# Moving two score steps between the last value products, and storing the halves of each down scale row adjacent in DRAM

## The diff under test

The scores of steps 0 and 1 are placed after the second and third quarter of the last value product (its fourth quarter comes behind them), each with its late maximum unit. The turning of the first group's maxima and their placing (turn_maxima, place_rows) come one value product earlier, and the gates are turned to rows and kept earlier. ScalarE copies the last values only after the exponentials of step 1. Step 1 writes its exponentials in the third slot of prob, as the second still holds the weights of the values. Step 0's products wait for all value tiles but the last. In DRAM the two halves of a down scale row lie side by side ([11, 2, 512] in place of [2, 5632]); they are split on 11 partitions of 1,024 elements in place of 128 of 88, in the place of gab, whose load moves behind the first four packed pieces.

```diff
--- before.py
+++ after.py
@@ -90,6 +90,8 @@
     LAG = 2
     SLOTS = 3
     ROWS_AT = PLACES - 1
+    SLOT_OF = [(0, 2, 1)[u % SLOTS] for u in range(len(STEPS))]
+    SOON = 2
     SB_BANKS = 4
 
     NGU, NDN = KT * GU_PIECES, IT
@@ -110,7 +112,6 @@
     HIGH_OUT_AT = range(3, 3 + KT)
     LOW_OUT_AT = range(4, 4 + KT)
     GAB_AT = PLACES - 1
-    DSC = IT * D // P
     GU_UNITS = [(n, s, kp) for n in range(IT) for s in range(2) for kp in range(KT // 2)]
     GU_BANKS = 4
     WARM_UP, STAY_WARM = 28, 10
@@ -188,6 +189,7 @@
         x1 = at("x1", "parts", 0, [P, RT, D])
         gate_rows = at("gate_rows", "parts", 4096, [P, 2, D])
         gab = at("gab_sb", "gab", 0, [P, D])
+        dn_split = at("dn_split", "gab", 0, [IT, 2, D], F16)
         packed = at("packed_sb", "late", 0, [P, RING, PW], I32)
         w_dn = at("w_dn", "keys", 0, [P, IT, 2, D], F32R)
 
@@ -239,7 +241,6 @@
         minus_mean2 = small("minus_mean2", [P, RT])
         sq = small("sq", [P, RT])
         rms = small("rms", [P, 2, RT])
-        dn_split = small("dn_split", [P, 2, DSC], F16)
         sc_gu = sc[:, :].rearrange("p (o k) -> p o k", k=KT)
 
         def bank(name):
@@ -437,13 +438,14 @@
                 if e == NE - 2:
 
                     sp.wait_ge(dn_halved, 2)
-                    sp.dma_start(io["down_parts"].rearrange("l (p c) -> p l c", c=DSC), dn_split[:, :, :]).then_inc(dn_stored, 16)
-                    sp.dma_start(gab[:, :], io["b_out"].partition_broadcast(P)).then_inc(b_loaded, 16)
+                    sp.dma_start(io["down_parts"], dn_split[:, :, :]).then_inc(dn_stored, 16)
                 if e == NE - 1:
 
                     sp.wait_ge(mods_ready, 6)
                     for n in range(RING):
                         load_piece(n)
+                    sp.wait_ge(dn_stored, 16)
+                    sp.dma_start(gab[:, :], io["b_out"].partition_broadcast(P)).then_inc(b_loaded, 16)
                     sp.wait_ge(tp_done, NE * KT)
                     sp.dma_start(wo_stage[:, :, :], io["w_out"].rearrange("k p d -> p k d")).then_inc(wo_loaded, 16)
                 for n in range(KT):
@@ -458,14 +460,12 @@
 
             def load_scale(d):
 
-                if d == 0:
-                    sp.wait_ge(dn_stored, 16)
                 if d == SCALES - 1:
 
                     sp.wait_ge(bias_added, RT)
                 if d >= SCALES:
                     sp.wait_ge(decoded, NGU + d - SCALES + 1)
-                sp.dma_start(down_scale[d % SCALES][:, :, :], io["down_parts"][:, d * D:(d + 1) * D].partition_broadcast(P))\
+                sp.dma_start(down_scale[d % SCALES][:, :, :], io["down_parts"][d].partition_broadcast(P))\
                   .then_inc(scale_loaded[d % SCALES], 16)
 
             for n in range(RING + KT, NEARLY + RING):
@@ -727,7 +727,7 @@
             load_x(2)
             act.dma_start(shift[:, :], io["shifts"]).then_inc(tables_loaded, 16)
             act.dma_start(sc16[:, :], io["scales"]).then_inc(tables_loaded, 16)
-            act.dma_start(dn_split[:, 1, :], io["down_scales"].rearrange("(p c) -> p c", c=DSC)).then_inc(dn_loaded, 16)
+            act.dma_start(dn_split[:, 1, :], io["down_scales"].rearrange("(n d) -> n d", d=D)).then_inc(dn_loaded, 16)
             act.wait_ge(bias_loaded, 16)
             for e in range(NE):
                 for n in range(KT):
@@ -758,14 +758,16 @@
                     if e + 1 < NE and n < 2:
                         modulate(e + 1, 2 * n)
                         modulate(e + 1, 2 * n + 1)
+                    if (e, n) == (NE - 1, TC - 2):
+                        place_rows(0)
                     if (e, n) == (NE - 1, TC - 1):
-                        place_rows(0)
+                        continue
                     if e + 1 == OWN and n == 0:
                         deviation(e + 2)
                     copy_values(e, n)
                     if (e, KT + n) in LATE_SUMS_AT:
                         late_sums(LATE_SUMS_AT[e, KT + n])
-                    if (e, n) == (NE - 1, 2):
+                    if (e, n) == (NE - 1, 0):
                         keep_gates()
                     if e + 1 == OWN:
                         if n < 2:
@@ -783,13 +785,15 @@
 
             for u, (g, ms) in enumerate(STEPS):
                 place = u % PLACES
+                if u == SOON:
+                    copy_values(NE - 1, TC - 1)
                 for j in range(HG):
                     i = u * HG + j
                     act.wait_ge(sc_ready, i + 1)
                     if j == 0 and u >= SLOTS:
 
                         act.wait_ge(sums_done, u - SLOTS + 1)
-                    nc.scalar.activation(prob[:, u % SLOTS, j, 0:seen_in(ms)], sc_ps[i % SB_BANKS][:, 0:seen_in(ms)],
+                    nc.scalar.activation(prob[:, SLOT_OF[u], j, 0:seen_in(ms)], sc_ps[i % SB_BANKS][:, 0:seen_in(ms)],
                                          ACT.Exp, scale=HD ** -0.5).then_inc(prob_ready, 1)
                     if j == HG // 2 - 1:
 
@@ -1107,7 +1111,7 @@
                 cap = cap_ps[:, 0:RK].rearrange("p (j b r) -> p j b r", j=1, b=1).to_broadcast([P, HG, 2, RK])
                 for m in ms:
                     at0, w = part_of(ms, m, 0).start, R - 2 * m * RK
-                    blk = prob[:, u % SLOTS, :, at0:at0 + 2 * w].rearrange("p j (b r) -> p j b r", b=2)[:, :, :, 0:RK]
+                    blk = prob[:, SLOT_OF[u], :, at0:at0 + 2 * w].rearrange("p j (b r) -> p j b r", b=2)[:, :, :, 0:RK]
                     nc.vector.tensor_tensor(blk, blk, cap, ALU.min).then_inc(prob_cut, 1)
 
             for u, (g, ms) in enumerate(STEPS):
@@ -1273,6 +1277,27 @@
                         maxima(units[f])
                 last.then_inc(qk_ready, 1)
 
+            def scores(u, heads):
+
+                g, ms = STEPS[u]
+                if u % PLACES == 0 and 0 in heads:
+                    pe.wait_ge(rows_placed, HG * (g + 1))
+                    if g == 0:
+                        pe.wait_ge(stack_rows_set, H)
+                        pe.wait_ge(gates_placed, 2)
+                        pe.wait_ge(qk_lo_done, NE * KT)
+                for j in heads:
+                    i, h = u * HG + j, g * HG + j
+                    if i >= SB_BANKS:
+                        pe.wait_ge(prob_ready, i - SB_BANKS + 1)
+                    for m in ms:
+                        for b in range(2):
+                            kt = 2 * m + b
+                            last = nc.tensor.matmul(sc_ps[i % SB_BANKS][:, part_of(ms, m, b)],
+                                                    k_st[0:STACK, h, kt * P:(kt + 1) * P], q_st[0:STACK, h, kt * RK:R],
+                                                    start=True, stop=True)
+                    last.then_inc(sc_ready, 1)
+
             def project_values(e, n, units):
 
                 t = v_unit(e, n)
@@ -1288,8 +1313,11 @@
                                                 start=(f == 0 and m == 0), stop=(f == KT - 1 and m == 2))
                     if f < KT - 1:
                         maxima(units[f])
-                    if (e, n, f) == (NE - 1, TC - 1, 1):
+                    if (e, n, f) == (NE - 1, TC - 2, 2):
                         turn_maxima(0)
+                    if (e, n) == (NE - 1, TC - 1) and f in (1, 2):
+                        scores(f - 1, range(HG))
+                        maxima(late_unit(f - 1))
                 last.then_inc(v_ready, 1)
 
             def maxima(todo):
@@ -1358,30 +1386,9 @@
                         turn(e + 1, 2 * n)
                         turn(e + 1, 2 * n + 1)
                     project_values(e, n, units_at(e, KT + n))
-                    if (e, n) == (NE - 1, 1):
+                    if (e, n) == (NE - 1, 0):
                         gates_to_rows(0)
                         gates_to_rows(1)
...
             def weighted(u, part, done):
 
@@ -1390,8 +1397,8 @@
                 place = u % PLACES
                 if part == 0:
                     pe.wait_ge(prob_cut, PARTS_CUT[u])
-                    if u == 0:
-                        pe.wait_ge(v_evac, ST)
+                    if u in (0, SOON):
+                        pe.wait_ge(v_evac, ST if u else ST - 1)
                     if place == 0 and g >= 2:
 
                         pe.wait_ge(y_scaled, g - 1)
@@ -1402,7 +1409,7 @@
                         rows = slice(j * HD, (j + 1) * HD)
                         stat = v[:, kt, h * HD:(h + 1) * HD] if part == 0 else ones[:, 0:HD]
                         last = nc.tensor.matmul(y_ps[g % 2][rows, part * R + kt * RK:(part + 1) * R], stat,
-                                                prob[:, u % SLOTS, j, part_of(ms, m, b)],
+                                                prob[:, SLOT_OF[u], j, part_of(ms, m, b)],
                                                 start=(place == 0 and b == 0 and part == 0),
                                                 stop=(place == PLACES - 1 and m == ms[-1] and b == 1 and part == 1),
```

(7 more changed lines are left out.)

## What the kernel has to compute

```python
h = _layernorm(x) * (1 + ca) + sa
q, k, v = split(h @ w_qkv + b_qkv)                 # 16 heads of 32, 2048 rows, D = 512
attn = softmax(where(causal, q @ k.T / sqrt(32), -inf))
x = x + ga * ((attn @ v) @ w_out + b_out)
h = _layernorm(x) * (1 + cb) + sb
gate, up = split(h @ dequant_fp4(gate_up_packed, gate_up_scales))   # 1408 each
y = (silu(gate) * up) @ dequant_fp4(down_packed, down_scales)       # scales: 11 rows of 512
x = x + gb * y / rms(y)
```

## Where the time went without the edit

| | before |
|---|---|
| time, 3 runs | 273.08 us median (271.02 to 275.48) |
| the profiled execution's own time | 273.51 us |
| its span (slowest core, core 3) | 271.7 us |
| spans of the 8 cores | 263.4 to 271.7 us |
| TensorE busy | 243.6 us (90%) |
| VectorE busy | 191.3 us (70%) |
| ScalarE busy | 160.6 us (59%) |
| GpSimd busy | 129.9 us (48%) |
| DMA moved | 40.58 MB in 31,119 packets |

### One profiled run, no edit

One profiled execution on the slowest core, in us unless ns is written; L12 is line 12 of the kernel. 1 busy time (PEld: TensorE's weight loads), 2 busy tenths in 40 slices (PEclk: granted clock), 3 DMA queues, 4 the chain that ended last, 5 costly groups with the idle time before them and its releaser, 6 DMA issues.

```text
span 271.7 us, 6006 instructions; the slowest of 8 cores (263.4 to 271.7 us)
## 1 busy us (share of the span) xinstructions
PE 243.6 (90%) x2318; PEld 180.7 (67%) x2318; DVE 191.3 (70%) x396; ACT 160.6 (59%) x325; POOL 129.9 (48%) x132
## 2 busy tenths in 40 slices
PE   4699999985999989999999798999759996999991
PEld 2598789963666657666665456767637874688770
DVE  2689770474357993579999979999665377887744
ACT  5548677626934298622212759696824717987762
POOL 1042832576482073997001705369693302787760
PEclk9979999999999999999999979999959999999998
DMA  7999788857696776059798397339971000000001
GB/s 145 307 313 299 225 222 194 238 129 207 163 320 185 165 230 187 9 144 312 205 243 225 79 207 257 59 90 156 140 203 26 6 0 2 0 0 2 2 1 77
DMA packets 31119, 40.58 MB, mean 149 GB/s; under 512 B 3313, under 2 KB 19953, under 8 KB 31090
## 3 DMA queue, kind: packets, MB, share of 16 engines
q1 hardware_dynamic: 26816, 32.81, 46.8%
q10 hardware_dynamic: 4274, 7.38, 9.6%
HBM read 34.92 MB, written 5.27 MB: 148 GB/s over the span
## 4 chain that ended last, share of the span: by engine, by line
PE 35%; DVE 24%; ACT 12%; issue 9%; POOL 9%; DMA 8%; SPq 1%; POOLq 0%; ACTq 0%; DVEq 0%
PE bank L1287 12%; PE bank L1404 8%; DMA q_parts<-parts 6%; POOL gsum L603 6%; DVE banks_mx L978 5%; DVE max_part L983 3%; ACT prob L792 3%; DMA xs<-in_x 2%; POOL w_lo_v L565 2%; DVE banks_tp L978 2%; PE banks_mx L1308 2%; DVE packed_sb L1007 2%; PE bank L1381 2%; PE banks_tp L1228 2%; DVE parts L964 2%
## 5 line engine op out<-in xcount | busy, mean ns | idle before, releaser
L792 ACT ACTIVATE prob<-bank 128x480 f32<-128x480 f32 (+2 forms) x40 | 19.3, 535 | 18.5 <-PE bank L1381 18.4
L523 POOL TENSOR_TENSOR mod_late<-mod_late,c_keep 128x512 f32<-128x512 f32 x16 | 20.0, 1281 | 20.0 <-DMA mod_late<-in_wmod 20.0
L983 DVE TENSOR_REDUCE max_part<-banks_mx 128x2 f32<-128x1024 f32 x14 | 17.1, 1223 | 16.3 <-PE banks_mx L1308 16.3
L689 ACT ACTIVATE parts<-bank,bias_col 128x512 f16<-128x512 f32 (+1 forms) x20 | 12.8, 642 | 26.4 <-PE bank L1270 20.5
L964 DVE SCALAR_TENSOR_TENSOR parts<-bank,bias_col,parts 128x512 f16<-128x512 f32 (+1 forms) x20 | 13.8, 691 | 20.1 <-ACT parts L689 20.1
L514 POOL TENSOR_TENSOR w_dn<-packed_sb,down_scale 128x512 fp32r<-128x512 f16 x18 | 20.7, 1170 | 14.8 <-DVE packed_sb L1024 13.3
L1176 DVE SCALAR_TENSOR_TENSOR gu<-bank,sc,gu 128x256 f32<-128x256 f32 x44 | 19.7, 481 | 6.6 <-ACT gu L825 6.4
L697 ACT COPY v<-bank 128x512 f32<-128x512 f32 x16 | 9.4, 586 | 23.9 <-PE bank L1287 23.9
L825 ACT ACTIVATE gu<-bank,sc 128x256 f32<-128x256 f32 x44 | 19.0, 471 | 5.2 <-PE bank L1458 5.1
L1456 PE MATMUL bank<-h_hi,w_gu_sb 128*128 128x256 f16 x88 | 20.1, 274 | 1.8 <-DVE h_lo L1171 1.2
L1404 PE MATMUL bank<-prob,v 128*32 128x16 f32 (+15 forms) x512 | 20.8, 299 | 0.0
(11 more groups left out here) (182 smaller groups left out, 679.5 us busy)
## 6 DMA issues: line engine op xcount, KB each, us to landing
k_st<-k_parts SPq DMA_DIRECT2D x48, 128.0 KB, 3.6
packed_sb<-in_packed_gu SPq DMA_DIRECT2D x16, 352.0 KB, 5.1
k_parts<-parts SPq DMA_DIRECT2D x16, 256.0 KB, 4.2
mod_late<-in_wmod ACTq DMA_DIRECT2D x4, 1024.0 KB, 8.7
xs<-in_x ACTq DMA_DIRECT2D x3, 1024.0 KB, 12.1
packed_sb<-in_packed_dn SPq DMA_DIRECT2D x11, 256.0 KB, 5.2
down_scale<-down_parts SPq DMA_DIRECT2D x9, 256.0 KB, 8.2
w_stage<-in_w_qkv SPq DMA_DIRECT2D x2, 1024.0 KB, 15.2
```

The source lines that it names most:

```text
L523: nc.gpsimd.tensor_tensor(mod_late[n % 2][:, f, :], mod_late[n % 2][:, f, :], c_keep[:, :], ALU.mult)\
L792: nc.scalar.activation(prob[:, u % SLOTS, j, 0:seen_in(ms)], sc_ps[i % SB_BANKS][:, 0:seen_in(ms)], ACT.Exp, scale=HD ** -0.5).then_inc(pr ...
L983: nc.vector.reduce_max(max_part[:, h - 1:h + 1, b], (mxs, tps)[MAX_BANKS[n] // 2][:, :, :], X)\
```

## Expected

VectorE, not TensorE, was taken to bound the kernel where the scores move. From 273.1 us, 1.0 for idle time, 0.6 for the clock and 1.5 for queues and the stop came off: 270.0 us, range 266.0 to 273.5.

## Timing with the edit

Run time went down by 1.1%.

| | before | changed |
|---|---|---|
| time, median of 7 runs | 272.82 us (270.64 to 275.48) | 269.57 us (268.28 to 270.76) |
| ratio | | 0.9888, 95% interval 0.9856 to 0.992 |
| the profiled execution's own time | 273.51 us | 269.57 us |
| spans of the 8 cores | 263.4 to 271.7, mean 268.0 us | 261.1 to 267.8, mean 265.0 us |

A second timing of the same change gave 0.9837 (0.9782 to 0.9892), its own median 269.89 us. The two ratios say faster by 1.1 and 1.6%, their intervals by 0.8 to 2.2%. In some executions, whatever the kernel, the cores of one die show a lower clock and take longer; the ratios leave these executions out, and where a profiled execution is such a one, only the cores of the other die are read.

The account below looks back on a forecast made before the run.

Parts of the forecast that it names:

- VectorE bounds the start of attention: Where the scores move, VectorE, not TensorE, was said to bound: busy 6.46 of 6.60 us from 151.2 to 157.8 us.
- 1.0 us for the exponentials that start some 2 us earlier: Start of attention: earlier exponentials, with a quarter value product behind them, gain 1 us of TensorE's 2.19 idle us.
- 0.6 us for the clock, at an even chance of keeping it: After TensorE's idle time at the first weighted products: full clock saves 1.25 us over 5.20 us, counted as 0.6.
- 1.5 us from less full queues and TensorE's unexplained stop: Core 3's 3.98 us stop at 195.75 us and slow clock after: if full queues cause it, 1.5 of 6.3 us return.
- Half a microsecond for the split on 11 partitions, off or barely on the path: The split of scale rows costs VectorE an estimated half microsecond, much earlier in the kernel than the moved scores.
- The counter-case: Late maximum halts TensorE inside the last value product, scale loads start later, clock falls in both places: adds 2 us, to 275.

## Looking back

### Why the prediction was right, and what each of its steps measured

The prediction was 270.0 us, within 2% of before but faster; the kernel took 269.57 us against 272.82 (ratio 0.9888, 0.9856 to 0.992). The total was right, in part by luck: of the three terms in its sum (1.0, 0.6 and 1.5 us) the first gained nothing and the second was about a third of what it should have been, and the two errors cancel.

The main cause of the outcome is two gains of about 1.6 us each on the mean core of the profiled executions. TensorE's clock no longer falls where attention starts (the 8.22 us between the first masked exponentials and the second group's maxima became 6.55). And TensorE stopped less near 195 to 202 us, where it waits for packets of its own instructions behind full transfer queues (the 18.84 us in which these stops lie became 17.25; six cores had a stop of over 1 us before, two in each of two profiles of the changed kernel). The clock's part is shown. That less traffic removes the stops is shown too; how much of the second gain comes from the layout and how much from the new order is not.

- **VectorE bounds the start of attention.** Right. On average the first masking of exponentials by VectorE started at 156.18 us before and 156.14 after, although the maxima were placed 1.87 us earlier. VectorE was busy 6.87 and then 6.83 us from 151 to 158 us on core 3.
- **1.0 us for the exponentials that start some 2 us earlier.** This step failed, in its premise and in its size. The first exponential started at 151.0 us before and 151.2 after, on average. The turning of the maxima now stands one value product earlier, where it waits for VectorE to finish them (0.63 us on core 7), and ScalarE copies the values of an earlier tile before it takes the exponentials. What was gained is 0.04 us at the first masking. Dummy matmuls in TensorE's waits, with nothing moved, did as well as the new order within half a per cent: 0.9858 (0.9809 to 0.9907) beside 0.9837 (0.9782 to 0.9892), both with the new layout.
- **0.6 us for the clock, at an even chance of keeping it.** Right mechanism, mis-sized. In the first profile of the changed kernel all eight cores kept full clock from 151 to 164 us, in the second seven; before, all eight lost it for a part. From the first masking to the second group's maxima it gave 1.67 us. The clock's loss in that stretch before, as (1 - granted clock) times length, averaged 2.15 us; why 0.5 us of it did not come back was not tested. On core 3, from which the term was read, the full price was sized well (1.25 us forecast, 7.9 us became 6.6), but it is one of the milder cores (1.74 us of clock lost, core 0 3.12), and the even chance halved the term. It came out at about a third. With six dummy transposes in the waits and no work moved the same stretch took 6.43 us, which shows that the clock makes the gain.
- **1.5 us from less full queues and TensorE's unexplained stop.** Right in size and in kind, though it was a guess at the time: the stop had no cause yet, and how much of it would go was not worked out. It measured 1.59 us. That the stops hang on the transfers was shown by loading only 16 of 128 partitions of the later scale rows: every stop went, the stage took 16.6 to 16.7 us on all cores, and the kernel took 0.9923 of before (0.9872 to 0.9974). Each stop of over 1 us, in all the other profiles, ended 1.3 to 1.6 us after the end of a late packet of TensorE's own program. The new layout with the scores left where they were gave 0.9949 (0.992 to 0.9978) and 16.96 us. But the moved scores with the old layout gave 17.41 us, nearly all of the 1.59 us, so that the whole term belongs to the layout, as the prediction has it, is not shown.
- **Half a microsecond for the split on 11 partitions, off or barely on the path.** Right. The two operations took 1.96 us in place of 1.40, means of the eight cores (on one core 0.9 to 2.7 us), and with the layout alone the first maxima were placed at 148.65 us against 148.86 before: off the path.
- **The counter-case: a halt inside the last value product, later scale loads and a second fall of the clock, 2 us in all.** The halt came (0.81 us on core 7 in front of the second late maximum), and the first scale load was issued 2.2 us later (at 155.7 us in place of 153.5, means of the eight cores); with the kernel faster by 3 us, neither cost anything that shows. The clock did fall earlier, from 145 to 151 us, on one core of the second profile of the changed kernel and on four with the moved scores and the old layout. The time from the placed maxima to the first masking was 8.5 to 9.4 us on these five, no longer than on the others (8.6 to 9.7 us); on the one core the fall also reached into the next stretch, which took 6.95 us in place of 6.56.

Half by half the ratios don't add up: the moved scores alone took 0.9992 of before (0.9959 to 1.0025), the new layout alone 0.9949, and both together 0.9888 and 0.9837. Part of this may be the kernel before, whose median was 272.18 us beside the halves, but 272.82 and 274.64 us beside the whole; the medians of the changed kernels themselves lie closer (270.97 and 270.06 us for the halves, 269.57 and 269.89 for the whole). What is left is not explained. It is not that the slowest core hides what the mean core gains: with the moved scores alone the slowest fell by 0.9 us and the mean by 1.0.

Extract from the timeline of core 7 of the changed kernel: TensorE waits for VectorE's maxima before it can turn them (0.63 us), the first exponential starts at 151.19 us, and TensorE waits again for the bank of the late maxima (0.81 us).

```profile
147.16 0.28 PE L1352 MATMUL banks_tp<-ident,max 128*4 128x128 f16 x3 [0.63 <-DVE max L1003]
147.48 1.54 ACT L704 ACTIVATE q_st<-banks_tp,ident 4x256 f16<-4x256 f32 x4 [4.03 <-PE banks_tp L1352]
...
151.19 1.06 ACT L796 ACTIVATE prob<-bank 128x496 f32<-128x496 f32 x2 [1.56 <-PE bank L1296]
...
154.34 0.41 PE L1336 MATMUL banks_mx<-k_st,q_st 96*64 96x512 f16 x2 [0.81 <-DVE max_part L982]
```

### What to carry to other kernels

Where TensorE waits for a bounding engine, look at the granted clock behind the wait on every core, not on the slowest alone: here the wait itself cost little, and the fall behind it 1.67 us. Work moved into such a wait pays through the clock even when it shortens no chain, and a few dummy matmuls are a cheap test of that. A stop of one engine that ends in nothing the profile shows, beside a DMA share near 1, is worth a run with less traffic, also when no visible wait names a transfer. Count the engine's instructions up to the stop: where it is one of a few fixed counts on all cores and stays when other instructions are put in front, it is the program that comes late, and not the data.

### What the runs showed of the hardware that was not expected

TensorE stopped for up to 4.30 us between 195 and 200 us with no wait that the profile names:

```profile
199.73 1.01 PE L1381 MATMUL bank<-q_st,k_st 100*128 100x256 f16 x4 [4.30 <-issue]
```

In eight profiled executions there were 21 stops of more than 1 us between 160 and 216 us. All lie behind 1451, 1578, 1706 or 1833 matmuls of the core's program, and all end 1.3 to 1.6 us after the end of a packet of the instruction queue, though TensorE reads none of the traffic that fills the queues. In the stop of 4.30 us the packet started only at 197.28 us, 1.9 us after TensorE had stopped; with 16 of 128 partitions in the later scale loads it started some 130 matmuls ahead, and there was no stop. The Trainium skill, "Runtime: NRT & Kernel Launch", section "Instruction fetch mechanics", says that an engine's program is fetched in blocks of 16 KiB through a DMA queue of its own, at a cost that is mostly hidden. The instruction queue in the profile of the kernel before agrees with the block (18 packets, 0.29 MB, so 16 KB each). The cost is hidden here only while the queues leave room: beside a DMA share of 0.93 it was up to 4.30 us.

```profile
q8 instruction: 18, 0.29, 0.5%
```

With runs of 2,048 bytes in place of 1,024 the same 256 KB landed in 6.0 us in place of 8.2 with the layout alone, and in 7.3 in the changed kernel, though two kernels with the old layout had 6.8 and 7.0 as well (medians of the slowest core). Over the eleven rows of all eight cores the medians are 7.1, 5.0 and 6.1 us for the three kernels with runs of 1,024 bytes and 4.9 to 5.6 us for the four with 2,048, so the gain of one row is not shown. The Trainium skill, "DMA: Bandwidth & Descriptors", section "Specifications", gives 512 B as the smallest transfer for line rate. By that both layouts would move alike, and the landings do not speak against it. With the order of before the new layout still took the kernel to 0.9949 (0.992 to 0.9978) and the stage with the stops from 18.84 to 16.96 us; by which path, no run here shows.
